# First blocks of the experts as tiles 0 to 15, loaded after a test on chip of whether the last chunk is needed, in a fused attention and mixture-of-experts kernel

### What is the reference?

```python
def xattn(query, kv):                      # 16 heads of 16 features
    q = query @ Wq.T
    gate = sigmoid(query @ Wg.T + bg)
    k, v = split(kv @ Wkv.T)
    q, k = feature_map(q), feature_map(k)  # x + 1 above 0, exp(x) below
    kv_summary = einsum('bhsd,bhse->bhde', k, v)
    z = 1 / (einsum('bhld,bhd->bhl', q, k.sum(-2)) + 1e-6)
    attn = einsum('bhld,bhde->bhle', q, kv_summary) * z
    return (attn * gate) @ Wo.T

def moe(xf):                               # E = 16 experts, hidden 176, top K = 2
    shared = silu(xf @ sw1[0]) @ sw2[0]
    scores = sigmoid(xf @ gate_w.T)
    # 4 groups of 4 experts: a group's score is the sum of its two best;
    # the 2 best groups stay, and the 2 best experts in them
    tw, ti = top_k(masked, 2);  tw = tw / tw.sum()
    out = shared + sum over e of combine[:, e] * (silu(xf @ w1[e]) @ w2[e])

x = x + tanh(g_xattn) * xattn(layernorm(x), ctx_2048)
x = x + tanh(g_ffn) * moe(layernorm(x))
```

### What does the change do?

Tiles 0 to 15 become the first block of each expert's region, in the order of the experts, so that their block and expert are known without a table. The table is worked out for the other 31 tiles alone. VectorE takes the smallest of the 16 experts' counts of rows ahead of the last chunk; if it is under 128, a flag is 1, otherwise 0. SyncE reads the flag and, before the first loads, waits for the sends of chunks 0 to 2, and on the semaphore `s_all_sent` for the flag plus one: GpSimd raises it to 1 at its start and to 2 when the last chunk's sends have landed. From tile 15 on, loads wait for everything. GpSimd itself now waits for the last chunk's sends before it scatters results.

Each padding write has a semaphore of its own, and a first load waits for its own region's alone; the one into the spare tile is waited for later. SyncE issues padding writes 0 to 5 ahead of the loads and 6 to 10 between them, ScalarE 11 to 15. TensorE waits for the flag in place of the table, and for the shared products' results at the first expert product. The shared products stand in another order: up products come forward, and group 1's down products go ahead of the last chunk's count; ScalarE's order follows. The declarations of the smaller tables and the semaphores are left out of the diff.

```diff
--- before.py
+++ after.py
@@ -88,6 +88,7 @@
     CHUNKS = B // SEND
     WCH = E // PAIRS
     PADS_ACT = 5
+    PADS_FIRST = 6
     CL, CN = constants_layout(B, E)
     with ExitStack() as ctx:
...
@@ -408,37 +413,54 @@
             blocks = sent_rows.rearrange("(n p) d -> n p d", p=P)
             sp.wait_ge(s_pad_row, 2)
-            sp.dma_start(blocks[E * BLOCKS, :, :], pad_row[:, :]).then_inc(s_padded, 16)
+            sp.dma_start(blocks[E * BLOCKS, :, :], pad_row[:, :]).then_inc(s_spare, 16)
             sp.wait_ge(s_pad_at, 1)
-            for e in range(PADS_ACT, E):
+            def pad(e):
                 at = sp.value_load(pad_at[0:1, e:e + 1], min_val=0, max_val=E * REGION - P)
-                sp.dma_start(sent_rows[bass.ds(at, P), :], pad_row[:, :]).then_inc(s_padded, 16)
-            sp.wait_ge(s_used, 1)
-            used = [sp.value_load(used_tiles[0:1, k:k + 1], min_val=(k + 1) * N // P, max_val=TILES) for k in range(TOPK)]
-            sp.wait_ge(s_table, 1)
-            sp.wait_ge(s_padded, 16 * (E + 1))
-            for k in range(TOPK):
-                for g in range(B // SEND):
+                sp.dma_start(sent_rows[bass.ds(at, P), :], pad_row[:, :]).then_inc(s_pad[e], 16)
+            for e in range(PADS_FIRST):
+                pad(e)
+            sp.wait_ge(s_late, 1)
+            late = sp.value_load(rows_late[0:1, 0:1], min_val=0, max_val=1)
+            for g in range(CHUNKS - 1):
+                for k in range(TOPK):
                     sp.wait_ge(s_sent[k][g], 16 * SEND)
+            sp.wait_ge(s_all_sent, late + 1)
+            def load_first(u):
+                e, slot, _ = spot(0, u)
+                sp.wait_ge(s_pad[e], 16)
+                sp.dma_start(xg[:, slot, :], blocks[e * BLOCKS, :, :]).then_inc(s_xg[slot], 16)
             def load_rows(it, u):
                 t, slot, turn = spot(it, u)
-                if not isinstance(turn, int) or turn >= 1:
-                    y_slot, y_turn = result_spot(it, u)
-                    sp.wait_ge(s_yst[y_slot], 16 * (y_turn + 1 - RING // YRING))
+                y_slot, y_turn = result_spot(it, u)
+                sp.wait_ge(s_yst[y_slot], 16 * (y_turn + 1 - RING // YRING))
                 n = sp.value_load(tile_block[0:1, bass.ds(t, 1)], min_val=0, max_val=E * BLOCKS)
                 sp.dma_start(xg[:, slot, :], blocks[bass.ds(n, 1), :, :].rearrange("a p d -> (a p) d")).then_inc(s_xg[slot], 16)
             for u in range(SKIP, U):
-                load_rows(0, u)
+                load_first(u)
+                if PADS_FIRST + u - SKIP < E - PADS_ACT:
+                    pad(PADS_FIRST + u - SKIP)
+            sp.wait_ge(s_all_sent, 2)
+            sp.wait_ge(s_spare, 16)
+            sp.wait_ge(s_pad[E - 1], 16)
+            sp.wait_ge(s_table, 1)
             with sp.Fori(1, NB) as it:
                 for u in range(U):
                     load_rows(it, u)
+            sp.wait_ge(s_used, 1)
+            used = [sp.value_load(used_tiles[0:1, k:k + 1], min_val=E, max_val=TILES) for k in range(TOPK)]
             sp.wait_ge(s_shared, N // SG)
             results_v = expert_out.rearrange("(k b p) d -> k p b d", p=P, k=TOPK)
@@ -459,7 +481,7 @@
         @block.gpsimd
         def _(pool):
-            nc.gpsimd.memset(minus_one[:, :], -1.0)
+            nc.gpsimd.memset(minus_one[:, :], -1.0).then_inc(s_all_sent, 1)
             nc.gpsimd.memset(eps[:, :], LN_EPS)
             nc.gpsimd.memset(minus_half[:, :], -0.5).then_inc(s_half, 1)
             pool.wait_ge(s_half, 1)
@@ -555,6 +577,9 @@
             send(1, 2)
             send(0, 3)
             send(1, 3)
+            for k in range(TOPK):
+                pool.wait_ge(s_sent[k][CHUNKS - 1], 16 * SEND)
+            nc.gpsimd.memset(minus_one[:, :], -1.0).then_inc(s_all_sent, 1)
             def scatter_results(t):
@@ -703,11 +728,13 @@
                 act.wait_ge(s_xn2, j + 1)
                 nc.scalar.copy(pay2[:, at:at + 2, 0:D], pay[:, 2 * j:2 * j + 2, 0:D]).then_inc(s_copied, 1)
-            def pads(first, last):
-                for e in range(first, last):
-                    at = act.value_load(pad_at[0:1, e:e + 1], min_val=0, max_val=E * REGION - P)
-                    act.dma_start(sent_rows[bass.ds(at, P), :], pad_row[:, :]).then_inc(s_padded, 16)
+            def pad(n):
+                e = E - PADS_ACT + n
+                if n == 0:
+                    act.wait_ge(s_pad_at, 1)
+                at = act.value_load(pad_at[0:1, e:e + 1], min_val=0, max_val=E * REGION - P)
+                act.dma_start(sent_rows[bass.ds(at, P), :], pad_row[:, :]).then_inc(s_pad[e], 16)
             second_ln(PAIRS - 2)
             shared_hidden(0)
@@ -715,22 +742,25 @@
             score_exp(PAIRS - 2)
             second_ln(PAIRS - 1)
             second_norm(PAIRS - 1)
-            score_exp(PAIRS - 1)
-            copy_rows(PAIRS - 2)
-            copy_rows(PAIRS - 1)
-            shared_hidden(1)
             act.wait_ge(s_x2, PAIRS)
             shared_out(0, 0)
             shared_out(0, 1)
+            score_exp(PAIRS - 1)
+            shared_hidden(1)
             shared_hidden(2)
-            act.wait_ge(s_pad_at, 1)
-            pads(0, 1)
+            copy_rows(PAIRS - 2)
+            shared_out(1, 0)
+            copy_rows(PAIRS - 1)
+            shared_out(1, 1)
+            pad(0)
+            pad(1)
             shared_hidden(3)
-            for g in range(1, N // SG):
+            for g in range(2, N // SG):
                 for h in range(2):
-                    n = 2 * g + h - 1
                     shared_out(g, h)
-                    pads(min(n, PADS_ACT), min(n + 1, PADS_ACT))
+                    n = 2 * (g - 1) + h
+                    if n < PADS_ACT:
+                        pad(n)
             def rows(it, u):
@@ -1049,26 +1079,33 @@
             read_places(3)
             slots(3)
-            tl = [P, E, B]
+            step(V.tensor_reduce(fewest[:, :], places[3][0:1, 0:E], AX.X, ALU.min))
+            V.tensor_scalar(rows_late[:, :], fewest[:, :], P - 0.5, None, ALU.is_lt).then_inc(s_late, 1)
+            tl = [P, E, B - 1]
             step(V.tensor_tensor(more[:, :, :], counts[:, :].unsqueeze(2).to_broadcast(tl),
-                                 const("rows_before").unsqueeze(1).to_broadcast(tl), ALU.is_gt))
+                                 const("rows_before")[:, 1:B].unsqueeze(1).to_broadcast(tl), ALU.is_gt))
             step(V.tensor_reduce(ntiles[:, :], more[:, :, :], AX.X, ALU.add))
-            step(V.tensor_tensor_scan(tile_end[:, :], ones_e[:, :], ntiles[:, :], 0.0, ALU.mult, ALU.add))
-            tt = [1, TILES, E]
+            step(V.tensor_tensor_scan(tile_end[:, :], ones_e[:, :], ntiles[:, :], float(E), ALU.mult, ALU.add))
+            tt = [1, LATER, E]
+            later = slice(E, TILES)
             V.tensor_scalar(blocks_left[:, :], ntiles[0:1, :], -1.0, float(BLOCKS), ALU.mult, ALU.add)
             step(V.tensor_tensor(ended[:, :, :], tile_end[0:1, :].unsqueeze(1).to_broadcast(tt),
-                                 const("tile_no")[0:1, 0:TILES].unsqueeze(2).to_broadcast(tt), ALU.is_le))
+                                 const("tile_no")[0:1, later].unsqueeze(2).to_broadcast(tt), ALU.is_le))
             V.tensor_reduce(tile_expert_f[:, :], ended[:, :, :], AX.X, ALU.add)
             step(V.tensor_tensor(jump[:, :, :], ended[:, :, :], blocks_left[:, :].unsqueeze(1).to_broadcast(tt), ALU.mult))
             step(V.tensor_reduce(jumped[:, :], jump[:, :, :], AX.X, ALU.add))
-            V.tensor_scalar(tile_expert_c[:, :], tile_expert_f[:, :], float(E - 1), None, ALU.min)
-            step(V.tensor_tensor(tile_at[:, :], jumped[:, :], const("tile_no")[0:1, 0:TILES], ALU.add))
-            step(V.tensor_scalar(tile_at_c[:, :], tile_at[:, :], float(E * BLOCKS), None, ALU.min))
-            V.tensor_copy(tile_expert[:, :], tile_expert_c[:, :])
-            V.tensor_copy(tile_block[:, :], tile_at_c[:, :]).then_inc(s_table, 1)
+            V.tensor_scalar(tile_expert[:, later], tile_expert_f[:, :], float(E - 1), None, ALU.min)
+            V.memset(tile_expert[:, E - 1:E], E - 1)
+            V.memset(tile_block[:, E - 1:E], (E - 1) * BLOCKS)
+            step(V.scalar_tensor_tensor(tile_at[:, :], jumped[:, :], 1.0 - E, const("tile_no")[0:1, later], ALU.add, ALU.add))
+            V.tensor_scalar(tile_block[:, later], tile_at[:, :], float(E * BLOCKS), None, ALU.min).then_inc(s_table, 1)
             V.tensor_copy(used_tiles[:, :], tile_end[0:1, E - TOPK:E]).then_inc(s_used, 1)
             for g in range(N // SG):
                 tiles = slice(g * SGT, (g + 1) * SGT)
@@ -1326,29 +1363,31 @@
             pe.wait_ge(s_qpart, PAIRS)
             pe.wait_ge(s_g, PAIRS)
             shared_up(0, 0)
+            shared_up(0, 1)
             transpose_attention(PAIRS - 1)
-            shared_up(0, 1)
+            shared_up(1, 0)
             project_out(PAIRS - 1)
             pe.wait_ge(s_places, 2)
```

(39 more changed lines are left out.)

### What does the profiler show before the change?

The page is one execution under the profiler, slowest core; times in us unless marked ns, Lnnn a source line. Parts: engine busy times, 40 slices in busy tenths (PEclk is TensorE's granted clock), DMA queues, the critical chain, the costliest instruction groups (busy, mean ns, idle before and its releaser), DMA issues.

```text
span 261.2 us, 5097 instructions
## 1 busy us (share of the span) xinstructions
PE 222.3 (85%) x1332; PEld 187.2 (72%) x1333; DVE 149.2 (57%) x427; ACT 108.3 (41%) x241; POOL 124.8 (48%) x168
## 2 busy tenths in 40 slices
PE   0889999999889987979967929999999999999800
PEld 0366989899788977845535719999999889998600
DVE  1852656375959595567879212444444444444594
ACT  1262666758383835255713404333334333333100
POOL 1755243352426838167658701454554545555520
PEclk9999999999999997999999968999999999999975
DMA  6891522405050641112236824654544434225968
GB/s 220 252 300 54 153 87 66 128 25 151 3 151 1 211 155 40 43 40 80 83 112 235 243 82 121 185 151 131 151 125 124 135 107 119 85 74 168 343 197 296
DMA packets 33567, 35.44 MB, mean 136 GB/s; under 512 B 4566, under 2 KB 31112, under 8 KB 33547
## 3 DMA queue, kind: packets, MB, share of 16 engines
q1 hardware_dynamic: 26912, 24.58, 32.0%
q0 software_dynamic: 3792, 8.43, 9.2%
q10 hardware_dynamic: 2843, 2.19, 2.7%
HBM read 22.41 MB, written 14.73 MB: 142 GB/s over the span
## 4 chain that ended last, share of the span: by engine, by line
PE 55%; DVE 16%; POOL 10%; issue 7%; DMA 6%; ACT 2%; SPq 1%; DVEq 1%; ACTq 0%; POOLq 0%
PE ps_nd L1369 11%; PE ps_o L1387 8%; PE ps_g L1387 8%; POOL sent_rows L535 7%; PE ps_kv L1378 4%; PE ps_kv L1137 4%; DMA sent_rows<-pay,slot_u 3%; PE ps_o L1200 3%; DMA wkv_sb<-in_wkvT 2%; PE ps_kv L1148 2%; PE ps_t L1361 2%; DVE x_all L1114 2%; PE ps_q L1361 2%; PE ps_q L1160 2%; PE ps_g L1160 2%
## 5 line engine op out<-in xcount | busy, mean ns | idle before, releaser
L562 POOL DMA_INDIRECT expert_out<-y_sb,xg x47 | 46.6, 992 | 53.0 <-DVE y_sb L1091 52.4
L535 POOL DMA_INDIRECT sent_rows<-pay,slot_u x32 | 33.1, 1035 | 12.1 <-issue 8.6
L1083 DVE COPY xn<-ps_kv 88x256 f32<-88x256 f32 x47 | 19.8, 420 | 30.1 <-PE ps_kv L1378 30.1
L1369 PE MATMUL ps_nd<-w_sb,xnT 128*128 x188 | 36.7, 319 | 0.0
L1369 PEld LDWEIGHTS ps_nd<-w_sb,xnT 128*128 128x128 f32 x188 | 29.1, 195 | 0.1
L1387 PE MATMUL ps_o<-w_sb,xn 88*128 x96 | 25.0, 382 | 0.0
L1387 PE MATMUL ps_g<-w_sb,xn 88*128 x92 | 23.7, 379 | 0.0
L493 POOL TENSOR_TENSOR ctx_lo<-ctx_sb,ctx_hi 128x512 fp32r<-128x512 f32 x6 | 8.3, 1389 | 25.9 <-ACT ctx_hi L594 25.9
L747 ACT ACTIVATE h_sb<-ps_nd 128x176 f32<-128x176 f32 x47 | 14.9, 318 | 12.9 <-PE ps_nd L1369 12.9
L740 ACT COPY xnT<-ps_q 128x256 f32<-128x256 f32 x24 | 8.9, 372 | 27.2 <-PE ps_q L1361 27.1
L1091 DVE TENSOR_SCALAR y_sb<-ps_o,xg 128x256 f32<-128x256 f32 x24 | 11.6, 484 | 12.4 <-PE ps_o L1387 12.4
(11 more groups left out here) (174 smaller groups left out, 512.3 us busy)
## 6 DMA issues: line engine op xcount, KB each, us to landing
xg<-sent_rows SPq DMA_DIRECT2D x47, 129.0 KB, 2.1
w_sb<-in_w SPq DMA_DIRECT2D x32, 176.0 KB
early<-expert_out SPq DMA_DIRECT2D x16, 256.0 KB, 4.9
ctx_sb<-in_ctxT SPq DMA_DIRECT2D x8, 256.0 KB, 2.7
out_x<-x_all SPq DMA_DIRECT2D x8, 256.0 KB, 2.8
sent_rows<-pad_row SPq DMA_DIRECT2D x12, 129.0 KB, 3.3
early<-in_x SPq DMA_DIRECT2D x1, 1280.0 KB, 14.6
expert_out<-y_sb,xg POOLq DMA_INDIRECT x47, 2.5
```

Source lines behind the costliest of these rows:

```text
L535: pool.indirect_dma_start(sent_rows, bass.IndirectOffsetOnAxis(ap=slot_u[:, k, b:b + 1], axis=0), row, None).then_inc(s_sent[k][chunk], 16)
L562: pool.indirect_dma_start(expert_out, bass.IndirectOffsetOnAxis(ap=xg[:, t % RING, D:D + 1].bitcast(U32), axis=0), y_sb[:, t % YRING, :], ...
L1083: V.tensor_copy(hT[:, u % 2, :], ps_hT[u % 2]).then_inc(s_hT, 1)
L1369: last = mm(ps_h[u % 2], xgT[:, u % 2, k * P:(k + 1) * P], w1_sb[:, bass.ds(e * (KC * HID) + k * HID, HID)], start=(k == 0), stop=(k == KC ...
```

### What were the times without the change?

| | us |
|---|---|
| time, median of three | 262.82 |
| time of the profiled execution | 263.01 |
| its span in the profile | 261.2 |
| TensorE busy in the span (85%) | 222.3 |
| GpSimd busy (48%) | 124.8 |
| last shared product ends | 149.58 |
| first tile's rows are transposed | 154.87 |
| last expert product ends | 247.21 |

### What did the forecast say?

The prediction took row sends to bound the kernel between attention and experts. 262.8 - 9.4 (earlier first expert product) - 1 (clock) + 2 (padding writes, DMA sharing) = 254.4; it predicted 254.5 us, range 251.8 to 258.5.

### What happened to the run time?

Change in run time: -3.3%.

The changed kernel takes 255.31 us (median of four, 254.73 to 258.68), the kernel before 263.09 (median of four, 261.68 to 264.31). The ratio is 0.967, with a 95% interval of 0.963 to 0.972. The profiled execution took 255.82 us, its span is 253.9.

What follows compares the result with a forecast made beforehand.

Steps and rivals of the forecast that it cites:

- What bounded the start of the tiles: Between attention and experts: row sends bind; the last leaves at 149.25 us, lands 2.66 later, first tile's load takes 2.08.
- The flag: Test ahead of the last chunk: mean count 192 rows per expert, 128 needed, so it says "not late".
- The first load: Start of the tiles: issue near 143 us behind six padding writes, rows near 145.5 to 146.5, first expert product about 147.
- The end of the shared products: TensorE ahead of the tiles: the reordering fills a 1.90 us wait and an earlier one; shared work ends near 146 to 147.
- the charge for group 1's down products ahead of the last chunk's count: Ahead of the tiles: putting these products before the count delays padding by about 1 us.
- The missing idle time returns about 1 us of clock: TensorE around the start of the tiles: less idle time gives back about 1 us through the granted clock.
- The loss to padding writes between loads and to crowded DMA engines: First loads of the tiles: five more padding writes between them and heavier DMA sharing take back about 2 us.
- the gain at the start of the tiles: First expert product moves from about 156.4 to about 147 us: 9.4 us.
- What the reordering is for: Shared products ahead of the tiles: the first expert product waits for them all; reordering fills waits, ending them near 146 to 147.
- The way to no gain: First loads: one expert under 128 rows, loads wait for everything, later padding writes between, about 263 us; chance within 1% 0.12.

### Why was the prediction right, and where its steps were not?

The main cause of the measured outcome, 255.3 us against 263.1, is that the first fifteen tiles are loaded without waiting for the last chunk of sent rows. With the flag forced to 1 and all the rest of the change in place the kernel took 266.6 us. In most executions this pays only together with the new order of the shared products: early loads with the old order had a median of 263.0 us. The forecast of 254.5 us, range 251.8 to 258.5, held.

**What bounded the start of the tiles** was said to be the last chunk's sends, their landing and the load behind it. This was right. The new order of shared products put alone into the kernel before freed TensorE earlier and took 265.4 us: it then waited 12.95 us for rows in place of 5.28.

**The flag** was taken to come out as 0, from a mean of 192 rows per expert against 128 needed. Right: the first load left at 142.50 us, the last chunk had landed at 153.67.

**The first load** was placed near 143 us behind six padding writes, its rows near 145.5 to 146.5, the first expert product near 147. They came at 142.50, 146.35 and 147.99, against 156.44 for that product before: 8.4 us where 9.4 was forecast. About 1.0 us of the 8.4 was there before any changed instruction ran (the first shared product started at 108.70 against 109.73). With two padding writes in front in place of six, the load left at 140.54 us, which shows that SyncE's queue held it.

**The end of the shared products** was forecast for 146 to 147 us and came at 143.16. The step that failed is the charge for group 1's down products ahead of the last chunk's count. They were said to delay padding by about 1 us; the count moved from 132.58 to 131.75 us, and behind a start that was 1.0 us earlier in that trace this is 0.2 us later:

```profile
132.58 0.55 PE L1261 MATMUL ps_t<-chosen,ones_b 128*128 128x16 bf16 x16 [2.00 <-DVE chosen L887]
...
131.75 0.55 PE L1298 MATMUL ps_t<-chosen,ones_b 128*128 128x16 bf16 x16
```

Nearly all of the 3.6 us of matmuls fitted into time that had been idle. The forecast also counted two idle times as filled, of 1.90 us and an earlier one; three are gone, of 1.41, 2.00 and 1.90 us. Without these 5.3 us and the trace's 1.0 us, 149.58 becomes 143.3, close to what came. It cost the sum nothing, since rows came later still.

**"The missing idle time returns about 1 us of clock"** failed. TensorE still waited 3.19 us for rows, and its granted clock was 0.60 over 143 to 151 us, at half clock while it worked on the first two tiles.

**The loss to padding writes between loads and to crowded DMA engines**, put at about 2 us, was sized too high. From the first expert product to the end of the last, the time grew from 90.8 us (247.21 - 156.44) to 91.5 us (239.53 - 147.99), by 0.8 us. About 0.4 us of that is TensorE's wait for the third tile, whose load took 4.05 us:

```profile
149.81 0.69 PE L1400 MATMUL ps_q<-cst,xg 128*128 128x128 f32 x2 [0.43 <-DMA xg<-sent_rows]
```

The rest, about 0.3 us by estimate, is the clock: half clock lasted 3.5 us into the tiles (147.99 to about 151.5, the clock being 0.75 over 151 to 152), where it had lasted 2.2 us (156.44 to about 158.6, 0.68 over 158 to 159). Whether padding writes or crowding made that load slow was not tried apart. So three terms of the sum were off: the gain at the start of the tiles was put 1.0 us too high, that of the clock about 1.3 us too high, and the loss about 1.6 us too high. That they left the sum within a microsecond of the measured 255.3 was luck.

**What the reordering is for** was missed, though the number came out. It was counted only as getting the shared work out of the way. Early loads with the old order took 255.0 to 256.9 us in three executions and 262.6 to 265.7 us in nine. In a traced execution of 263.0 us TensorE was at half clock from 141 to 158 us with work nearly throughout, behind idle gaps of 1.93 and 1.90 us. The same 32 matmuls took 13.99 us there and 7.14 us in a traced one of 256.9 us, with the same waits. When these gaps were filled with matmuls of no use, four of four executions took 255.5 to 258.6 us. So early loads are needed for the gain, and TensorE without gaps ahead of the tiles for having it in most executions. Ten of the twelve executions without filling were on another chip than the filled ones, so how often it happens is known only roughly.

**The way to no gain** was said to be a flag of 1, at about 263 us. The mechanism is there, but its price was mis-sized: 266.6 us, about 1% above the kernel before. The first expert product started at 158.08 us, 1.6 us later than in the kernel before. TensorE, freed earlier by the new order, idled 11.87 us, and its clock was 0.50 over 155 to 161 us and 0.66 over 161 to 165 us while it worked on tiles. Inputs with an expert of under 128 rows ahead of the last chunk would pay this.

The Trainium skill, page "TensorE: Matmul & The Clock Gate", section "Part 1: The HAM clock gate (the "warmup" mystery)", says that "the default state is throttled, and activity releases the throttle", and that the number of matmuls at half clock differs between runs of one kernel. The second agrees with the traces, as one kernel ran the same 32 matmuls at full clock in the execution of 256.9 us and at half clock in that of 263.0. By the first, activity should have brought the clock back; in the execution of 263.0 us it stayed at 0.50 from 141 to 153 us with TensorE busy for 12.00 of 12 us, and the measurement decides.

What stays open is why the clock falls in one execution and not in another with the same gaps.

### What carries over to other kernels?

Where a stage waits for the whole of an all-to-all exchange, find the part of its work that an earlier share of the data makes complete, and let a count taken on chip choose the wait; then look at the queue that issues the loads, since the next wait may be there (here six padding writes of 1.1 us each). Move other work into TensorE's idle time ahead of a stage bound by TensorE even where it ends nothing sooner: with gaps of 2 us there, 9 of 12 executions took 262.6 to 265.7 us and three took 255.0 to 256.9. Compare such kernels over several executions, with the clock of each, since the first trace may be the exception.

### What did the runs show of the hardware?

- Half clock can last some 17 us under a TensorE that is busy (in the traced execution of 263.0 us, 12.00 of 12 us from 141 to 153 us, at 0.50), behind gaps of no more than 1.93 us.
- With the idle time filled with matmuls of no use, four of four executions took 255.5 to 258.6 us; without, 9 of 12 took 262.6 to 265.7 and three 255.0 to 256.9.
- One indirect send on GpSimd held its engine for 3.99 to 4.80 us in the traces of all four kernels with the new order, at about 140.2 to 141.4 us; in the kernel before the longest took 1.51 us, with the old order and early loads 2.11. ScalarE's second padding write leaves about 1.1 us behind its first in the new order, and 6.3 us behind it in the kernel before. That they are the cause was not tried.
